# Expert results scattered to rows by choice and token, expert weights split once, and parts copied by ScalarE

**Trace summary.** One profiled execution on the slowest core, in us unless ns is written; L12 is line 12 of the kernel. 1 busy time (PEld: TensorE's weight loads), 2 busy tenths in 40 slices (PEclk: granted clock), 3 DMA queues, 4 the chain that ended last, 5 costly groups with the idle time before them and its releaser, 6 DMA issues. The chain is left out here.

```text
span 1198.1 us, 20284 instructions
## 1 busy us (share of the span) xinstructions
PE 985.3 (82%) x6587; PEld 738.0 (62%) x6620; DVE 817.4 (68%) x1652; ACT 572.5 (48%) x1142; POOL 438.5 (37%) x922
## 2 busy tenths in 40 slices
PE   4469999982587863799999746899999898999986
PEld 4369999981234432799999723555555554555555
DVE  6668777752698967677777465876767675776736
ACT  1023333332577861233333353456656565665674
POOL 0064444407777320644443076242534403021111
PEclk9999999995888985799999968999999998999998
DMA  9312222212111000122222135434344242434202
GB/s 293 104 45 54 54 56 55 54 33 64 32 41 42 21 27 10 47 56 54 58 54 54 37 114 140 122 91 129 88 127 140 75 118 77 131 86 132 80 2 71
DMA packets 86519, 91.98 MB, mean 77 GB/s; under 512 B 20624, under 2 KB 57616, under 8 KB 86352
## 3 DMA queue, kind: packets, MB, share of 16 engines
q1 hardware_dynamic: 76248, 70.18, 20.0%
q0 software_dynamic: 9088, 18.63, 6.8%
q10 hardware_dynamic: 1080, 1.87, 0.5%
HBM read 61.01 MB, written 30.67 MB: 77 GB/s over the span
## 5 line engine op out<-in xcount | busy, mean ns | idle before, releaser
L553 POOL DMA_INDIRECT m_XB<-xs_scratch,m_TOKEN x156 | 168.3, 1079 | 283.7 <-PE m_xp L652 147.9
L1573 ACT ACTIVATE a_PT<-a_scoret 128x512 f32<-128x512 f32 x320 | 185.5, 602 | 158.1 <-PE a_scoret L1762 121.7
L1355 DVE TENSOR_REDUCE a_RAW<-a_score 128x4 f32<-128x1024 f32 x128 | 154.9, 1215 | 101.0 <-remote 63.4
L626 ACT ACTIVATE m_G<-m_gp 128x512 f32<-128x512 f32 x156 | 93.6, 600 | 149.4 <-PE m_gp L665 148.2
L581 DVE TENSOR_TENSOR m_H<-m_up,m_G 128x512 f32<-128x512 f32 x156 | 107.3, 688 | 82.5 <-issue 71.8
L718 POOL DMA_INDIRECT c_GB<-ys_scratch,SLOT x128 | 126.4, 988 | 101.1 <-issue 34.8
L1749 PE MATMUL a_score<-a_KPAD,a_Q 128*128 128x512 f32 x320 | 147.3, 466 | 11.0 <-DMA a_KPAD<-qk_scratch 6.8
L1762 PE MATMUL a_scoret<-a_QPAD,a_K 128*128 128x512 f32 x320 | 151.0, 473 | 3.4 <-ACT a_PT L1573 2.7
L682 PE MATMUL m_yp<-W,m_H 128*128 x1248 | 152.2, 275 | 1.9 <-DVE m_H L581 1.9
L682 PEld LDWEIGHTS m_yp<-W,m_H 128*128 128x128 f32 x1248 | 146.2, 192 | 2.2 <-issue 2.2
L193 POOL TENSOR_TENSOR a_ln_m<-a_ln_ST 128x4 f32<-128x4 f32 x20 | 4.2, 208 | 275.2 <-DVE a_ln_ST L162 275.2
(11 more groups left out here) (347 smaller groups left out, 2084.1 us busy)
## 6 DMA issues: line engine op xcount, KB each, us to landing
ys_scratch<-m_Y SPq DMA_DIRECT2D x78, 128.0 KB, 1.8
a_Q<-qk_scratch SPq DMA_DIRECT2D x32, 256.0 KB
a_K<-qk_scratch SPq DMA_DIRECT2D x31, 256.0 KB
qk_scratch<-a_HI SPq DMA_DIRECT2D x28, 256.0 KB, 3.4
a_KPAD<-qk_scratch SPq DMA_DIRECT2D x126, 48.0 KB
a_QPAD<-qk_scratch SPq DMA_DIRECT2D x124, 48.0 KB
WS<-in_w_dram SPq DMA_DIRECT2D x2, 2048.0 KB, 13.0
qk_scratch<-a_LO SPq DMA_DIRECT2D x14, 256.0 KB, 3.8
```

What stands on the lines that cost most here:

```text
L553: nc.gpsimd.indirect_dma_start(XB[:, i % IN, t, :], None, XS, bass.IndirectOffsetOnAxis(ap=TOKEN[:, at:at + 1], axis=0)).then_inc(rows_in[ ...
L1355: nc.vector.tensor_reduce(out.rearrange("p o j -> p (o j)"), read, axis=AX.XY, op=ALU.max).then_inc(max_done, 1)
L1573: nc.scalar.activation(PT[:, s % 2, u, :], scoret[u % 2][:], ACT.Exp, scale=SCALE).then_inc(exp_done, 1)
```

**Timings so far.**

| engine | busy us | share |
|---|---|---|
| TensorE (PE) | 985.3 | 82% |
| VectorE (DVE) | 817.4 | 68% |
| ScalarE (ACT) | 572.5 | 48% |
| GpSimd (POOL) | 438.5 | 37% |

**Task.**

```python
x = x + 0.5 * _L0_ffn_ref(_layernorm(x), ...)    # 8 experts, each token goes to 2
x = x + _L0_attn_ref(_layernorm(x), ...)         # gated scan over chunks
x = x + 0.5 * _L0_ffn_ref(_layernorm(x), ...)    # the same experts again
x = x + 0.5 * _L1_ffn_ref(_layernorm(x), ...)
x = x + _L1_attn_ref(_layernorm(x), ...)
x = x + 0.5 * _L1_ffn_ref(_layernorm(x), ...)

def _L0_ffn_ref(hidden_states, gate_w, w1, w2, w3):
    logits = x @ gate_w
    mult, sel = _sparse_mixer_routing(logits)    # top 2, one weight for each
    w = jnp.sum(mult[:, :, None] * (sel[:, :, None] == jnp.arange(E)), axis=1)
    h = silu(einsum('th,ehf->etf', x, w1)) * einsum('th,ehf->etf', x, w3)
    return einsum('etf,efh,te->th', h, w2, w)
```

**Modification.** Scratch YS now has 2 T rows, one for each (choice, token), and spare rows for unused slots. The inversion keeps the choices apart (INV has two tiles), and from them VectorE computes TOKEN and PLACE, the row of each slot's result. GpSimd scatters each span's results (two indirect DMAs), six spans behind the gathers; the combinations load plain rows with SyncE's queue. The high and low parts of all experts' weights are made once in the first route (ScalarE copies, VectorE subtracts), and in the expert stage ScalarE copies the chosen expert's two parts into WC. The attention layer's loads of batches 4 and later stand between SyncE's other loads.

```diff
@@ route
+                            for e in range(E):
+                                dve.wait_ge(weights_high, e + 1)
+                                nc.vector.tensor_tensor(WLO[:, e], WLO[:, e].bitcast(F32), WHI[:, e].bitcast(F32),
+                                                        ALU.subtract)
                             dve.wait_ge(loaded["table"], 16)
                             dve.wait_ge(logits_done, B)
...
-                        ch.link(nc.vector.tensor_scalar(TOKEN[:], INV[:], float(MIDDLE), None, ALU.add))
+                        ch.link(nc.vector.tensor_copy(SECOND[:], INV[1][:]))
+                        ch.link(nc.vector.tensor_tensor(SIGNED[:], INV[0][:], SECOND[:], ALU.add))
+                        ch.link(nc.vector.scalar_tensor_tensor(out=LESS[:], in0=SIGNED[:], scalar=0.0, in1=SIGNED[:],
+                                                               op0=ALU.is_gt, op1=ALU.subtract))
+                        ch.link(nc.vector.tensor_scalar(TOKEN[:], LESS[:], -1.0, float(MIDDLE), ALU.mult, ALU.add))
...
+                            if b >= B // 2:
+                                act.wait_ge(loaded["w13"], 32)
+                                for e in range(2 * b - B, 2 * b - B + 2):
+                                    nc.scalar.activation(WHI[:, e], WLO[:, e].bitcast(F32), ACT.Copy).then_inc(weights_high, 1)
@@ run_experts
-                        for i in range(SPANS):
-                            sp.wait_ge(y_ready, i + 1)
-                            sp.dma_start(ys_t[:, i * SPAN:(i + 1) * SPAN, :], Y[:, i % OUT]).then_inc(rows_out[i % OUT], 16)
...
+                        def scatter(i):
+                            pool.wait_ge(y_ready, i + 1)
+                            for t in range(SPAN):
+                                at = i * SPAN + t
+                                nc.gpsimd.indirect_dma_start(
+                                    YS, bass.IndirectOffsetOnAxis(ap=PLACE[:, at:at + 1], axis=0),
+                                    Y[:, i % OUT, t, :], None).then_inc(rows_out[i % OUT], 16)
                         for i in range(SPANS):
+                            if i == BEHIND:
+                                pool.wait_ge(placed, 1)
+                            if i >= BEHIND:
+                                scatter(i - BEHIND)
                             some_wait(pool, x_turned, i - IN + 1)
...
+                        for i in range(SPANS - BEHIND, SPANS):
+                            scatter(i)
...
-                            nc.vector.tensor_copy(WC[:, i % 2:i % 2 + 1, G1:G3 + 1], whole).then_inc(w_high, 1)
-                            dve.wait_ge(w_high, i + 1)
-                            nc.vector.tensor_tensor(WC[:, i % 2:i % 2 + 1, L1:L3 + 1], whole,
-                                                    WC[:, i % 2:i % 2 + 1, G1:G3 + 1].bitcast(F32),
-                                                    ALU.subtract).then_inc(w_ready, 1)
...
+                        def weights(i, expert, tile, lines, done):
+                            some_wait(act, u_done, 2 * (i - 1))
+                            nc.scalar.activation(WC[:, i % 2:i % 2 + 1, lines], tile[:, bass.ds(expert, 1)].bitcast(F32),
+                                                 ACT.Copy).then_inc(done, 1)
...
                         for i in range(SPANS):
+                            if i + 1 < SPANS:
+                                expert = expert_of(act, i + 1)
+                                weights(i + 1, expert, WHI, slice(G1, G3 + 1), w_high)
                             silu(i, 0)
+                            if i + 1 < SPANS:
+                                weights(i + 1, expert, WLO, slice(L1, L3 + 1), w_ready)
                             if i + 1 < SPANS:
                                 high_x(i + 1)
@@ combine
-            def on_pool(pool, b, tiles=range(TPB)):
-
-                for u in tiles:
-                    some_wait(pool, added, (b - 2) * TPB + u + 1)
-                    for j in range(2):
-                        t, at = b * TPB + u, (b % 2 * TPB + u) * 2 + j
-                        nc.gpsimd.indirect_dma_start(
-                            GB[:, at, :], None, YS,
-                            bass.IndirectOffsetOnAxis(ap=SLOT[j][:, t:t + 1], axis=0)).then_inc(fetched[at], 16)
+            def load(eng, b):
+                some_wait(eng, added, (b - 1) * TPB)
+                for j in range(2):
+                    rows = slice(j * T + b * S, j * T + (b + 1) * S)
+                    eng.dma_start(by_choice[:, b % 2, :, j, :],
+                                  YS[rows, :].rearrange("(t p) d -> p t d", p=P)).then_inc(fetched[b % 2 * 2 + j], 16)
@@ scan_layer, SyncE
+                        load_sums(sp, 0)
+                        load_sums(sp, 1)
                         sp.dma_start(CONVD[:], conv_diag).then_inc(weights_in, 16)
...
@@ attention layer, SyncE
+                        for r in range(2):
+                            load_sums(sp, r)
                         sp.dma_start(FW[:], ffn_w).then_inc(fw_in, 16)
...
+                            if g == 1 and b + 5 < B:
+                                load_sums(sp, b + 5)
```

More of the change, by code:

```diff
@@ L73, in constant_table @@
     c[:, CONST["iota"]] = p
-    c[:, CONST["token"]] = p[:, None] + P * (np.arange(CHOICES) // 2)[None, :] - MIDDLE
+    token = p[:, None] + P * (np.arange(CHOICES) // 2)[None, :] - MIDDLE
+    c[:, CONST["token"]] = token + (token >= 0)
+    c[:, CONST["spare"]] = 2 * T + p[:, None] + P * np.arange(SLOT_TILES)[None, :]
     freq = (np.float32(1.0) / np.float32(ROPE_BASE) ** (np.arange(0, DH, 2, dtype=np.float32) / np.float32(DH)))
@@ L111, in build_macaron @@
         X = sb("X", [P, TILES, D])
-        SLOT = [sb(f"SLOT{j}", [P, TILES], U32) for j in range(2)]
         WT = [sb(f"WT{j}", [P, TILES]) for j in range(2)]
@@ L118, in build_macaron @@
         XS = nc.dram_tensor("xs_scratch", (T, D), F32).ap()
-        YS = nc.dram_tensor("ys_scratch", (SLOT_TILES * P, D), F32).ap()
+        YS = nc.dram_tensor("ys_scratch", (2 * T + SLOT_TILES * P, D), F32).ap()
         x_tok = x.rearrange("(t p) d -> p t d", p=P)
@@ L286, in experts @@
                 TOKEN = sb(n + "TOKEN", [P, SLOT_TILES], U32, inner)
+                SIGNED, LESS, SECOND = (sb(n + s, [P, SLOT_TILES], F32, inner) for s in ("SIGNED", "LESS", "SECOND"))
                 t8 = lambda s: sb(n + s, [P, TILES, E], F32, inner)
@@ L290, in experts, with route @@
                 exp_done = sem(n + "exp_done")
-                route(k, n, loaded, EID, TOKEN, AL, NUM, PR, M, exp_done)
-                run_experts(n, EID, TOKEN, AL, NUM, PR, M)
-        def route(k, n, loaded, EID, TOKEN, AL, NUM, PR, M, exp_done):
+                route(k, n, loaded, EID, (TOKEN, SIGNED, LESS, SECOND), AL, NUM, PR, M, exp_done)
+                run_experts(n, EID, (TOKEN, SIGNED, LESS, SECOND), AL, NUM, PR, M)
+        def route(k, n, loaded, EID, places, AL, NUM, PR, M, exp_done):
+            TOKEN, SIGNED, LESS, SECOND = places
             with ExitStack() as c:
@@ L321, in route @@
                 RK = ps(n + "RK", [P, 2, TILES, E], F32, c)
-                INV = ps(n + "INV", [P, SLOT_TILES], F32, c)
+                INV = [ps(f"{n}INV{j}", [P, SLOT_TILES], F32, c) for j in range(2)]
                 (xn_ready, turned, xt_ready, logits_done, num_ready, choice_ready, ranks_done, route_link,
@@ L327, in route @@
                 if k == 0:
-                    counts_ready = sem(n + "counts_ready")
+                    counts_ready, weights_high = sem(n + "counts_ready"), sem(n + "weights_high")
                     x_in = [sem(f"{n}x_in{q}") for q in range(4)]
@@ L345, in _ @@
                             sp.dma_start(GW[:], gate_w).then_inc(loaded["gate"], 16)
-                            sp.dma_start(WS[:, :, 0, :], w1.rearrange("e p f -> p e f")).then_inc(loaded["w13"], 16)
-                            sp.dma_start(WS[:, :, 1, :], w3.rearrange("e p f -> p e f")).then_inc(loaded["w13"], 16)
+                            sp.dma_start(WLO[:, :, 0, :].bitcast(F32), w1.rearrange("e p f -> p e f")).then_inc(loaded["w13"], 16)
+                            sp.dma_start(WLO[:, :, 1, :].bitcast(F32), w3.rearrange("e p f -> p e f")).then_inc(loaded["w13"], 16)
                             for b in range(B):
@@ L505, in _, with run_experts @@
                             for j in range(2):
-                                last = nc.tensor.matmul(INV[:], ROW1[:, t, :, j], TILEX[:, t, :, j],
-                                                        start=(t + j == 0), stop=(t + j == TILES))
+                                last = nc.tensor.matmul(INV[j][:], ROW1[:, t, :, j], TILEX[:, t, :, j],
+                                                        start=(t == 0), stop=(t == TILES - 1))
                         last.then_inc(inverse_done, 1)
-        def run_experts(n, EID, TOKEN, AL, NUM, PR, M):
+        def run_experts(n, EID, places, AL, NUM, PR, M):
```

(83 more changed lines are left out.)

12 lines of the change are left out of this document (2 added, 10 removed).

**Forecast.** TensorE was taken to bound both expert stages, so gains come only from the layers behind them: 19 us gained less 10 lost, 9 to 10 us faster, giving 1188 us, with a range of 1178 to 1204.

**Effect.** Change in run time: -0.64%.

The changed kernel takes 1188.21 us, median of ten runs, against 1197.30 us for the kernel before: a ratio of 0.9936, with a 95% interval of 0.992 to 0.9951. Its profiled execution took 1190.03 us, with a span of 1188.2 us.

The account below looks back on a forecast made before the run.

Parts of the forecast that it names:

- The direction: Whole kernel: faster by over 1% given chance 0.41, within 1% 0.48, slower by over 1% 0.11.
- the sum: Whole kernel: gains of 19 us less losses of 10, so 9 to 10 us faster.
- One statement: Both expert stages: TensorE is busy without a gap, so freeing VectorE there wins nothing.
- the ends of the expert stages: End of each expert stage: two scatters of 1.25 us and their landing replace one store, 2.8 us lost, 5.6 for both.
- the attention layer: Attention layer's start: VectorE waits for gathers, about 4 us gained; loads on its busy SP queue, 1 us lost.
- The scan layer: Scan layer: 8 us gained at its start by plain loads, about 7 of ScalarE's 11.5 us wait for GpSimd's norms within.
- The routes: Both routes: 1.5 us lost in the first to subtractions, and 1.7 us in all to three more small operations in each.
- the eight subtractions: First route: VectorE idles 8.8 us before reading the logits, eight subtractions of 1.2 us need 10, so 1.5 us lost.
- small operations: Both routes: three more small operations in each, 1.7 us lost in all.
- That GpSimd would fit: Expert stages: GpSimd needs 5.0 us a span against TensorE's 4.9; gathers running four spans ahead cover the 0.1 us deficit.
- That freeing VectorE in the expert stage wins nothing: Both expert stages: TensorE is busy without a gap, so VectorE's freed time there gains nothing.
- The way to a slower kernel: Expert stages: GpSimd's operations keep 1.08 us plus 0.30, 5.5 us a span, 10 us each beyond the lead, 1208 us.

**Why the prediction was right, and which of its terms were not.**

Forecast was 1188 us, in 1178 to 1204; measured were 1188.21 us, a ratio of 0.9936 (0.992 to 0.9951) to the kernel before. The direction and the sum held. That the sum came within 1 us is luck: in the profiles the ends of the expert stages cost 4.8 us more than forecast, and the attention layer gave 4.6 more, which is in part chance. One statement was wrong.

The main cause of the gain is that GpSimd no longer issues the combination's gathers ahead of the norms that it computes. The scan layer went from 186.16 to 170.57 us. With the 64 gathers put back into GpSimd's program, unread, while the sums used the plainly loaded rows, the layer took 185.99 us and the kernel 1202.95. So sooner rows alone gain nothing there; without the gathers' leaving GpSimd, none of the layer's 15.6 us is won. At the layer's start both are needed: before, the statistics that the first norm reads began only 12.4 us after the start, and now 6.3. A kernel with the norms ahead of the gathers was not run.

- The scan layer was forecast to gain 8 us at its start and 7 within, where ScalarE waits for GpSimd's norms. From its start to the first norm it now takes 7.3 us instead of 15.4, ScalarE's wait fell from 11.5 to 3.4, and the layer by 15.6 in all. Right, in size and in place.
- The attention layer was forecast to gain 4 us at its start, less 1 for more loads on its queue. The two profiles show 7.56. At the first transposes for TensorE it is 2.4 (18.7 us after the layer's start before, 16.3 after), since VectorE waits 6.97 us for weights that are loaded behind the rows. Of the rest, 5.2 came between the 17th and the 18th of the layer's 32 attention outputs, a stretch that took 17.9 us in the profile before and 12.7 after. But the kernel that changed the weights alone, with this layer as before, also took 12.7 us there, and 506.5 for the layer. So these 5.2 us belong to the one execution of the kernel before that was profiled. Five other kernels with the changed layer took 499.5 to 507.7 us for it, so one profile of each does not tell the term; a gain of 3 fits, and is not shown.
- The routes were forecast to lose 1.5 us to the eight subtractions and 0.85 each to small operations. The first lost 1.45 in all (0.66 of it before the logits are read), the second 0.81. Right for the second; the first was put about 0.9 too high.
- The ends of the expert stages were forecast to lose 2.8 us each, for two scatters and their landing in place of a store. They lost 5.4 and 5.0. The term was mis-sized because it ends with the landing, while the barrier also waits for the DRAIN of GpSimd's queue: at the first end the last scatter landed at 271.5 us, SyncE was at the barrier at 271.8, the DRAIN was over at 274.9, and the next layer began at 275.1. In the kernel before, GpSimd's DRAIN had ended 22 us ahead of the last result. With the last two spans stored plainly by SyncE it was over before the last result, the ends took 2.74 and 3.02 us, and the kernel 1179.53. Why the DRAIN goes on for 3.4 us after the landing is not shown.
- That GpSimd would fit was nearly right: 5.14 us a span against TensorE's 4.9, where 5.0 had been counted. The gathers' lead covered it until the last spans, in which TensorE waited about 1 us for rows in each stage. The expert stages changed by -0.60 and +1.16 us; measured against the kernel that changed the weights alone they are 1.0 and 3.3 us longer.
- That freeing VectorE in the expert stage wins nothing was wrong for the change as a whole. Alone, the weights' half (parts made once, copied by ScalarE) gives a ratio of 0.9984 (0.9966 to 1.0002), which no gain can be read from; its profile has the stages 1.6 and 2.1 us shorter, at the same 4.87 us for a span in their middle. But with the scatter, and the weights still made on VectorE in each span, the kernel took 1228.93 us, slower than before: expert stages of 222.15 and 218.06 us. The weights' half is worth 40.7 us once the scatter is there.

The way to a slower kernel that the prediction named, GpSimd's operations keeping a mean of 1.08 us so that it bounds the expert stages, is what happened with the scatter and the weights on VectorE: means of 1.10 and 1.13 us. It was priced at 10 us a stage and cost 22 and 16. That this comes from VectorE's operations running beside GpSimd's, and not from TensorE waiting for weights made late, is shown by adding to the changed kernel one operation of VectorE a span that nobody reads. A copy of 128x1024 made it 1204.99 us, a subtraction of two such tiles 1227.5. GpSimd's gathers and scatters took 19 and 39 us more in sum, the expert stages 18 and 36 (with the weights on VectorE 41 and 38), and what TensorE waited for was gathered rows.

On this the Trainium skill, "SBUF — State Buffer", section "Who interferes with whom", says that VectorE and GpSimd share a pair of ports, that a copy in a two-port mode, if it was issued first, blocks GpSimd for the whole instruction, and that an instruction of VectorE with two inputs in SBUF contends with a GpSimd instruction that reads SBUF. The traces fit that: a gather or scatter that started within the copy took 1.25 us in the mean, one within the subtraction 1.50, an untouched one 0.98, and both kinds ended about 0.86 us after VectorE's operation. In which mode the copy ran, no run here shows.

**What to carry to other kernels.**

Ask of an engine that issues gathers which of its own work stands behind them in program order; here moving the gathers to another queue gave the scan layer 15.6 us, though the longest waits of TensorE in it named ScalarE (43.6 us), which itself waited for GpSimd's norms. Before GpSimd is filled with indirect DMAs, look at what VectorE does beside it: one operation a span, off every path, cost 17 to 39 us by lengthening them. What counts at a barrier is when GpSimd's queue is done, not when its last transfer lands: ending each stage with a plain store in place of scatters brought the kernel 8.7 us (with any results in the last two spans left out). A change of two halves is measured by halves: here one alone gave no gain that could be read, the other lost 32 us, and together they gained 9.

**What the runs showed of the hardware that was not expected.**

- A copy or a subtraction of VectorE (128x1024, inputs in SBUF) holds up an indirect DMA of GpSimd that starts within it: the DMA's instruction ended, in the median, 0.86 us after VectorE's operation, where an untouched one takes 0.98 us in all. The subtraction lasts longer (1.22 us against 0.68) and cost more, 39.3 against 16.8 us for one a span.
- An expert stage that ends on GpSimd's scatter took 7.85 and 8.11 us from the last result to the next layer's first instruction of VectorE; one that ends on a plain store took 2.46 to 3.07. About 3.1 us of it is GpSimd's DRAIN: SyncE stood at the barrier from 271.8 us, and the DRAIN ran until 274.9.
